# Batch loops written out, and the quantised last stage shared between VectorE and ScalarE

## The chip, the cores and the metric

The kernel runs on one core of a Trainium2 chip. The metric is the device time of one execution, from three runs of the kernel before.

## The reference

Two decoder layers on x of 8 batches x 512 tokens x 256 features (float32), with a plain layer norm (`norm`, no scale or bias) ahead of each of six parts:

```python
x = x + attention(norm(x))        # L0: causal, 16 heads of 16, q, k, v through silu
x = x + cross_attention(norm(x), ctx, mask)          # L0: masked, 16 heads
x = x + experts(norm(x))          # L0: 8 experts, the best one for each token
x = x + retention_and_ffn(norm(x))                   # L1
x = x + cross_attention(norm(x), ctx)                # L1: no mask
x = x + quantised_product(norm(x), weight)           # L1: the last stage

def quantised_product(x, weight):                    # weight: 256 x 256
    w_scale = mean(abs(weight)) + 1e-8
    w_int = clip(round(weight / w_scale), -1, 1)
    a_scale = max(abs(x), axis=-1) + 1e-8            # one for each token
    a_int = clip(round(x / a_scale * 127), -128, 127)
    return (a_int @ w_int.T) * (w_scale * a_scale / 127)
```

## The kernel before

All of x (8 x 512 x 256) stays in SBUF as `x_res`, 4 tiles of 128 tokens a batch. Each attention is a projection phase (`phase_project`), a core phase (`phase_core`) and a last part that the core phase emits for the stage that follows: `OutputStage`, `RouteStage` or, after the third attention, `BitStage`, which is the last stage here. Each engine has its own program; they are ordered by semaphores alone.

**The batch loops.** In the projection, retention and core phases batches 0 and 1 are written out, batches 2 to 5 are a hardware loop (`Fori`) of two rounds with two batches in each, and batches 6 and 7 are written out again. In projection and retention the generator `pipelined` makes this loop; in `phase_core` each of the five engines has its own (lines L899, L1001, L1148, L1213, L1261). So each engine takes one branch back, from the end of batch 3 to the start of batch 4. In a core phase PE computes scores for the row maxima (L1041, line of DVE's maxima: L1228 in the masked cores, L1231 in the last), the transposed scores for ACT's exponentials (L1080, L1163) and the sums over the values (L1067). Three banks hold the scores, so PE can't go more than three score tiles ahead of DVE.

**The last stage.** For each batch `Output.products` (PE, L1337) multiplies the attention by its output weights into two of four banks, and `Output.sums` (DVE, L1347) adds them to x. Then come statistics (`Norm.statistics`: L206, L209, L211), the reciprocal root on POOL (L215), normalisation (`Norm.apply`, L221), the row maximum (L2169), three small steps, the scaling (L2177), rounding by adding and subtracting a large constant in two passes (L2180, L2190), all on DVE; eight transposes on PE (L2104), two copies on ACT (L2129), the product with the integer weights (PE, L2112), and the update of x (DVE, L2151), which ACT's queue then stores (L2120). On DVE the order within batch b is: normalise b, quantise b, update b - 1, sums and statistics of b + 1, last rounding pass of b. On PE the order is: output products of b + 1, transposes of b, integer product of b. The stage is straight code already (`unrolled`).

Of the kernel before, what the change touches and what calls it, by code (L numbers as in the profile page):

```python
# [10 lines left out]
ACT = mybir.ActivationFunctionType  # L11
# [3 lines left out]
P = 128  # L15
# [94 lines left out]
def batches(eng):  # L110


    for par in ALLX:
        yield 0, par, par
    with eng.Fori(1, B // 2) as it:
        for par in ALLX:
            yield it, par, it * 2 + par


def pipelined(eng):  # L120


    for par in ALLX:
        yield 0, par, par, par == 0, 2
    with eng.Fori(1, B // 2 - 1) as it:
        for par in ALLX:
            yield it, par, it * 2 + par, False, 2
    for par in ALLX:
        yield B // 2 - 1, par, B - 2 + par, False, 1 - par
# [569 lines left out]
def phase_core(k, tag, scale, project, follow, causal=False, mask=None, clear=False):  # L699
# [6 lines left out]
    with Phase(k, tag) as ph:  # L706
# [43 lines left out]
        with nc.Block() as block:  # L750
# [130 lines left out]
            @block.sync  # L881
            def _(sp):
                for done in before_core["stored"]:
                    sp.wait_ge(*done)
                sp.wait_ge(k.cleared, CLEARED[tag])
                if mask is not None:
                    sp.dma_start(raw_k[0][:, :, :], mask[1][0].rearrange("(i p) t -> p i t", p=P)).then_inc(s_raw0, 16)
                load_values(0, 0)
                if mask is not None:
                    load_mask(1, 1)  # L890
                load_half(0, 1, 1)
                load_half(1, 1, 1)
# [6 lines left out]
                with sp.Fori(1, B // 2 - 1) as it:  # L899
                    for par in ALLX:  # L900
                        sp_batch(it, par, it * 2 + par)
                sp_batch(B // 2 - 1, 0, B - 2, left=1)

            @block.gpsimd
            def _(pool):
# [95 lines left out]
                with pool.Fori(1, B // 2 - 1) as it:  # L1001
# [18 lines left out]
            def _(pe):  # L1020
# [127 lines left out]
                with pe.Fori(1, B // 2 - 1) as it:  # L1148
# [7 lines left out]
            def _(act):  # L1156
# [56 lines left out]
                with act.Fori(1, B // 2 - 1) as it:  # L1213
# [7 lines left out]
            def _(dve):  # L1221
# [36 lines left out]
                    maxima(u, 0, 0)  # L1258
                batch(0, 0, 0)
                batch(0, 1, 1)  # L1260
                with dve.Fori(1, B // 2 - 1) as it:  # L1261
                    for par in ALLX:
                        batch(it, par, it * 2 + par)
                batch(B // 2 - 1, 0, B - 2)
# [768 lines left out]
class BitStage:  # L2033


    def __init__(self, k, w, w_out, b_out, result):
        nc, ph = k.nc, Phase(k, "bit", "right")
        self.k, self.nc, self.ph, self.w, self.result = k, nc, ph, w, result
        self.out = Output(ph, w_out, b_out)
        self.out.atT = [ph.sb(f"atT{j}", [P, KC, N]) for j in range(ATTN_BUFS)]  # L2040
        self.norm = Norm(ph, "ln", EPS_X)
        self.wf = ph.sb("w", [P, KC, D])
        self.ident16, self.ones = ph.sb("ident16", [P, P], BF16), ph.sb("ones", [P, P])
        self.s_w, self.s_c = ph.sem("weights"), ph.sem("constants")

    def load_weights(self, sp):
# [2 lines left out]

    def constants(self, pool):  # L2050
        self.nc.gpsimd.memset(self.ones[:, :], 1.0).then_inc(self.s_c, 1)
        self.nc.gpsimd.tensor_copy(self.ident16[:, :], self.k.ident[:, :]).then_inc(self.s_c, 1)

    def power(self, pool, b):
# [5 lines left out]
    def emit(self, block, core):  # L2060
# [9 lines left out]
        xn, q = ph.two("xn", [P, TB, D]), ph.two("q", [P, TB, D])  # L2070
        a, inv, factor = ph.two("a", [P, TB]), ph.two("inv", [P, TB]), ph.two("factor", [P, TB])
        qi, qT = ph.two("qi", [P, TB, D], BF16), ph.two("qT", [P, KC, N], BF16)
        s_ws, s_wp = ph.sem("weight_steps"), ph.sem("weight_sum")
        s_xn, s_a, s_ae, s_inv, s_fac, s_q = (ph.pair(x) for x in ("xn", "amax", "amax_eps", "inverse", "factor", "quant_steps"))
        s_round = ph.pair("rounded")
# [8 lines left out]
        def _(pe):  # L2084
# [4 lines left out]
            pe.wait_ge(s_c, 2)  # L2089
# [4 lines left out]
            pe.wait_ge(*core["quads"])  # L2094
            pe.sem_inc(k.left, 1)
            for it, par, b, first, left in unrolled(pe):
                if left and not first:
                    attn_out.products(pe, b + 1)
                pe.wait_ge(s_qi[par], it + 1)

                pe.wait_ge(*before(s_qT, it, par, KC))
                for c in range(KC):
                    for i in range(TB):
                        last = nc.tensor.transpose(t_bank[c][:, i * P:(i + 1) * P], qi[par][:, i, c * P:(c + 1) * P], ident16[:, :])  # L2104
                last.then_inc(s_t[par], 1)
# [29 lines left out]
        def _(dve):  # L2135
# [19 lines left out]
            attn_out.sums(dve, 0)  # L2155
            wait_apart(ph, dve, attn_out.s_x[0], TB)
            norm.statistics(dve, 0, 0, src(0))
# [6 lines left out]
            step(nc.vector.tensor_scalar(wscale[:, :], wscale[:, :], 1.0 / 127.0, None, ALU.mult))  # L2164
            assert n[0] == WSTEPS
            for it, par, b, first, left in unrolled(dve):
                norm.apply(dve, par, it, src(b), lambda i: xn[par][:, i, :], s_xn[par])
                dve.wait_ge(s_xn[par], it * TB + TB)
                nc.vector.tensor_reduce(a[par][:, :], xn[par][:, :, :], AX.X, ALU.max, apply_absolute_value=True).then_inc(s_a[par], 1)  # L2169
                dve.wait_ge(s_a[par], it + 1)  # L2170
                nc.vector.tensor_scalar_add(a[par][:, :], a[par][:, :], 1e-8).then_inc(s_ae[par], 1)
                dve.wait_ge(s_ae[par], it + 1)
                nc.vector.reciprocal(inv[par][:, :], a[par][:, :]).then_inc(s_inv[par], 1)
                nc.vector.tensor_scalar(factor[par][:, :], a[par][:, :], wscale[:, :], None, ALU.mult).then_inc(s_fac[par], 1)
                dve.wait_ge(s_inv[par], it + 1)
# [3 lines left out]
                dve.wait_ge(s_q[par], it * TB + TB)  # L2179
                nc.vector.tensor_scalar(q[par][:, :, :], q[par][:, :, :], ROUND, ROUND + 127.0, ALU.add, ALU.min).then_inc(s_round[par], 1)  # L2180
                if not first:
                    update(*prior(it, par), b - 1)
                if left:
                    nit, npar = after(it, par)
                    attn_out.sums(dve, b + 1)
                    wait_apart(ph, dve, attn_out.s_x[npar], nit * TB + TB)
                    norm.statistics(dve, npar, nit, src(b + 1))
                dve.wait_ge(s_round[par], it + 1)
                dve.wait_ge(s_t[par], it)
# [71 lines left out]
```

## Time and profile before

| | us |
|---|---|
| median of 3 runs | 2690.97 (2690.39 to 2696.52) |
| the profiled execution, its own time | 2688.92 |
| its span, first to last instruction | 2687.2 |
| PE, DVE, ACT, POOL busy | 2294.4, 1523.9, 1246.2, 739.9 |

The span is 1.7 us shorter than the profiled execution's own time. The core phases run from 184 to 558, from 727 to 1247 and from 2163 to 2574 us of the span; the last stage runs from about 2575 us to the end at 2687.2 us. Engine names are PE (TensorE), PEld (its weight loads), DVE (VectorE), ACT (ScalarE), POOL (GpSimd) and SP (SyncE); a q behind a name is the engine's sequencer.

### The profile page before, as it was taken

The numbers are of one execution on the slowest core, as the hardware profiler recorded it, in microseconds if no ns is written. First come the engines' busy times: TensorE is split into PE (matmuls) and PEld (weight loads), VectorE is DVE, ScalarE is ACT, GpSimd is POOL, SyncE is SP. The second block draws the span as 40 slices with busy tenths as digits, with TensorE's granted clock in tenths as the row PEclk, the third lists the DMA queues.
The fourth block names the chain that finished last, engine by engine and source line by source line (L and its number), as shares of the span: only waits on it lengthen the run. The fifth ranks groups of instructions, "written<-read, shape, count | busy, mean of one in ns | idle before, by whom it ended". The sixth has DMA issues, their size and how long they took to land. (4 is left out here: it accounts for less than half of the span.)

```text
span 2687.2 us, 44354 instructions
## 1 busy us (share of the span) xinstructions
PE 2294.4 (85%) x12420; PEld 1208.0 (45%) x12469; DVE 1523.9 (57%) x4218; ACT 1246.2 (46%) x1914; POOL 739.9 (28%) x900
## 2 busy tenths in 40 slices
PE   7968979979789999999629999389996979999965
PEld 3423434456423333334529999256664612222233
DVE  6766757725567766773600000346644578878857
ACT  4635546525546665664103333123322747767730
POOL 4550112213533222212040000454442432212221
PEclk9978989998879999998759999699998979999987
DMA  3474565435854454523555554210002775646331
GB/s 129 156 199 106 134 150 126 120 110 169 262 141 103 118 125 116 128 94 113 196 183 187 182 176 156 79 33 0 0 0 74 253 199 117 149 100 139 105 104 54
DMA packets 218994, 341.87 MB, mean 127 GB/s; under 512 B 42052, under 2 KB 141892, under 8 KB 209476
## 3 DMA queue, kind: packets, MB, share of 16 engines
q1 hardware_dynamic: 186804, 272.61, 37.5%
q10 hardware_dynamic: 28944, 58.86, 6.5%
q0 software_dynamic: 3072, 8.39, 1.0%
q8 instruction: 71, 1.16, 0.2%
q14 instruction: 103, 0.84, 0.1%
HBM read 226.02 MB, written 111.80 MB: 126 GB/s over the span
## 5 line engine op out<-in xcount | busy, mean ns | idle before, releaser
L1163 ACT ACTIVATE core_probs<-core_t 128x1024 f32<-128x1024 f32 (+3 forms) x768 | 684.9, 915 | 412.4 <-PE core_t L1083 187.7
L1041 PE MATMUL core_s<-core_ks,core_qs 96*128 96x512 bf16 (+3 forms) x1536 | 514.1, 374 | 78.6 <-issue 37.5
L1080 PE MATMUL core_t<-core_qs,core_ks 99*128 99x512 bf16 (+3 forms) x1536 | 485.1, 361 | 28.6 <-DMA core_qs<-core_maxrow 24.2
L1228 DVE CUSTOM_DVE_ANT_0 core_scratch<-core_s,core_add_q 128x512 f32<-128x512 f32 x512 | 341.8, 690 | 152.3 <-PE core_s L1041 140.3
L1041 PEld LDWEIGHTS core_s<-core_ks,core_qs 96*128 96x128 bf16 x1536 | 147.1, 99 | 510.1 <-DVE core_rowmax L1228 232.7
L1067 PE MATMUL core_o<-core_probs,core_vs 128*32 128x512 f32 (+3 forms) x3072 | 371.5, 556 | 1.0 <-ACT core_probs L1163 0.9
L1231 DVE TENSOR_REDUCE core_rowmax<-core_s 128x1 f32<-128x512 f32 x512 | 325.3, 683 | 67.2 <-PE core_s L1041 60.4
L1228 DVE CUSTOM_DVE_ANT_0 core_scratch<-core_s,core_ahead_q 128x128 f32<-128x128 f32 (+3 forms) x512 | 236.7, 487 | 116.6 <-PE core_s L1041 100.4
L949 POOL CAST core_maxpart<-core_rowmax 128x16 bf16<-128x16 f32 x96 | 19.0, 198 | 861.8 <-issue 386.2
L1080 PEld LDWEIGHTS core_t<-core_qs,core_ks 99*128 99x128 bf16 x1536 | 147.7, 99 | 155.4 <-issue 30.5
L1786 DVE TENSOR_TENSOR moe_y<-moe_bank,moe_b 128x256 f32<-128x256 f32 x39 | 16.6, 425 | 323.9 <-PE moe_bank L1727 323.9
L1083 PE MATMUL core_t<-core_one_k,core_neg_ident 128*128 128x512 bf16 x464 | 178.2, 384 | 0.0
L879 POOL TENSOR_TENSOR core_turned<-core_turned,core_over 128x512 f32<-128x512 f32 x96 | 121.9, 1272 | 144.8 <-DMA core_over<-attn_recips 140.7
L335 POOL TENSOR_TENSOR proj_parts<-proj_rest,proj_parts 128x512 bf16<-128x512 f32 x96 | 121.8, 1298 | 111.0 <-ACT proj_parts L497 110.5
L1715 PE MATMUL moe_bank<-moe_xT,moe_w1t 128*128 128x128 f32 x1248 | 148.2, 278 | 2.9 <-DMA moe_w1t<-in_moe_w 2.5
L1715 PEld LDWEIGHTS moe_bank<-moe_xT,moe_w1t 128*128 128x128 f32 x1248 | 147.6, 194 | 5.7 <-issue 3.1
L1727 PE MATMUL moe_bank<-expert_w,moe_hidT 128*128 x624 | 141.0, 379 | 0.0
L1753 ACT ACTIVATE moe_xT<-moe_bank 128x256 f32<-128x256 f32 x39 | 15.0, 384 | 242.6 <-PE moe_bank L1704 242.6
L1067 PEld LDWEIGHTS core_o<-core_probs,core_vs 128*32 128x32 f32 x3072 | 60.9, 108 | 137.9 <-issue 76.4
L1727 PEld LDWEIGHTS moe_bank<-expert_w,moe_hidT 128*128 128x128 f32 x624 | 115.6, 190 | 14.2
L1899 PE MATMUL ret_bank<-ret_w,ret_g 128*128 128x256 f32 x512 | 115.6, 385 | 0.8 <-ACT ret_g L1947 0.8
L590 DVE TENSOR_TENSOR proj_rest<-proj_qk,proj_parts 128x512 f32<-128x512 f32 x96 | 79.6, 846 | 63.1 <-ACT proj_parts L492 59.0
(228 smaller groups left out, 3197.0 us busy)
## 6 DMA issues: line engine op xcount, KB each, us to landing
moe_w1t<-in_moe_w ACTq DMA_DIRECT2D x39, 1024.0 KB, 4.9
qk_split<-proj_parts SPq DMA_DIRECT2D x96, 384.0 KB, 3.0
v_heads<-proj_v SPq DMA_DIRECT2D x24, 1024.0 KB, 6.6
core_vs<-v_heads SPq DMA_DIRECT2D x24, 1024.0 KB, 10.7
core_over<-attn_recips SPq DMA_DIRECT2D x96, 256.0 KB
attn_turned<-core_turned SPq DMA_DIRECT2D x96, 256.0 KB, 6.9
core_qs<-qk_split SPq DMA_DIRECT2D x48, 384.0 KB, 5.7
core_ks<-qk_split SPq DMA_DIRECT2D x48, 384.0 KB, 8.2
```

Source lines behind the costliest of these rows:

```text
L335: nc.gpsimd.tensor_tensor(parts[par][:, s, m, part_at(s, 2), :], rest[j][:, :], parts[par][:, s, m, part_at(s, 1), :], ALU.subtract).then_ ...
L879: nc.gpsimd.tensor_tensor(turned[pb][q][:, :], turned[pb][q][:, :], over[q % 2][:, :], ALU.mult).then_inc(s_norm, 1)
L1041: nc.tensor.matmul(s_bank[slot_of(u) % RING_BANKS][:, 0:n], qs[par][0:SROWS, h, i * P:(i + 1) * P], ks[par][0:SROWS, h, 0:n], start=True, ...
L1067: last = nc.tensor.matmul(o_bank[j * VW:(j + 1) * VW, c0:N], vs[par][:, kt, (4 * q + j) * VW:(4 * q + j + 1) * VW], probs[s % 2][:, j, c0: ...
L1080: last = nc.tensor.matmul(out, ks[par][0:MROWS, h, kt * P:(kt + 1) * P], qs[par][0:MROWS, h, c0:N], start=True, stop=not masked)
L1083: last = nc.tensor.matmul(out, neg_ident[:, :], one_k[par][:, kt, :], start=False, stop=True)
L1163: nc.scalar.activation(probs[s % 2][:, 2 * pair:2 * pair + 2, c0:N], t_bank[pair][:, :, c0:N], ACT.Exp, scale=scale).then_inc(s_exp[pair], 1)
L1228: nc.vector.tensor_tensor_reduce(out=scratch[slot_of(u) % RING_BANKS][:, 0:n], in0=bank[:, 0:n], in1=add, scale=1.0, scalar=-3.0e38, op0=A ...
L1231: nc.vector.reduce_max(out, bank[:, 0:n], AX.X).then_inc(s_max, 1)
L1715: last = nc.tensor.matmul(ps[1 + 2 * par + half][:, f * P:(f + 1) * P], w1t[par][:, c, at:at + P], xT[par][:, c, :], start=(c == 0), stop= ...
L1727: last = nc.tensor.matmul(ps[5 + par][:, 0:D], hidT[par][:, c, :], k.w2[:, ds(e, 1), c, :], start=(c == 0), stop=(c == FC - 1))
L1899: last = nc.tensor.matmul(ps[6 + i // 2][:, (i % 2) * D:(i % 2 + 1) * D], g[:, f, i * P:(i + 1) * P], w2[:, f, :], start=(f == 0), stop=(f ...
```

## The change

It has two parts. The loops over batches 2 to 5 become Python loops, so that all eight batches are straight code with constants in place of registers; the loop over expert tiles stays a hardware loop. Shown is the generator and one engine of `phase_core`; the other four and the unused `batches` are changed in the same way.

In the last stage ACT takes the subtraction of the mean (`deviations`), the scaling with the rounding constant added, and the pass that subtracts the constant and writes the integers. DVE no longer normalises: it takes the maximum of the deviations and multiplies it by the reciprocal root afterwards. Sums and statistics of the next batch move to the head of DVE's batch (`front`), both rounding clamps become one pass, and PE's output products are those of batch b + 2 instead of b + 1.

```diff
 def pipelined(eng):
-    with eng.Fori(1, B // 2 - 1) as it:
+    for it in range(1, B // 2 - 1):
         for par in ALLX:
             yield it, par, it * 2 + par, False, 2
...
-                with dve.Fori(1, B // 2 - 1) as it:
+                for it in range(1, B // 2 - 1):
                     for par in ALLX:
                         batch(it, par, it * 2 + par)
...
+        self.nc.gpsimd.memset(self.add_round[:, :], ROUND).then_inc(self.s_c, 1)
+        self.nc.gpsimd.memset(self.less_round[:, :], -ROUND).then_inc(self.s_c, 1)
...
         @block.tensor
             for it, par, b, first, left in unrolled(pe):
-                if left and not first:
-                    attn_out.products(pe, b + 1)
+                if left == 2:
+                    attn_out.products(pe, b + 2)
                 pe.wait_ge(s_qi[par], it + 1)
...
         @block.scalar
+            def deviations(b, it, par):
+                act.wait_ge(s_mm[par], it + 1)
+                act.wait_ge(s_q[par], it * TB)
+                for i in range(TB):
+                    xi = k.x[:, ds(b * TB + i, 1), :].rearrange("p a d -> p (a d)")
+                    nc.scalar.activation(dev[par][:, i, :], xi, ACT.Identity, bias=minus_mean[par][:, i:i + 1]).then_inc(s_dev[par], 1)
...
+            act.wait_ge(s_c, 4)
+            deviations(0, 0, 0)
             for it, par, b, first, left in unrolled(act):
+                act.wait_ge(s_by[par], it + 1)
+                act.wait_ge(s_qi[par], it)
+                for i in range(TB):
+                    nc.scalar.activation(q[par][:, i, :], dev[par][:, i, :], ACT.Identity, bias=self.add_round[:, :],
+                                         scale=by[par][:, i:i + 1]).then_inc(s_q[par], 1)
+                if left:
+                    deviations(b + 1, *after(it, par))
+                act.wait_ge(s_round[par], it + 1)
+                act.wait_ge(s_t[par], it)
+                nc.scalar.activation(qi[par][:, :, :], q[par][:, :, :], ACT.Identity, bias=self.less_round[:, :]).then_inc(s_qi[par], 1)
                 if not first:
                     store(b - 1, *prior(it, par))
...
         @block.vector
+            def front(b, it, par):
+                attn_out.sums(dve, b)
+                wait_apart(ph, dve, attn_out.s_x[par], it * TB + TB)
+                norm.statistics(dve, par, it, src(b))
+                dve.wait_ge(s_dev[par], it * TB)
+                nc.vector.tensor_scalar(minus_mean[par][:, :], norm.mv[par][:, :, 0], -1.0, None, ALU.mult).then_inc(s_mm[par], 1)
...
             for it, par, b, first, left in unrolled(dve):
-                norm.apply(dve, par, it, src(b), lambda i: xn[par][:, i, :], s_xn[par])
-                nc.vector.tensor_reduce(a[par][:, :], xn[par][:, :, :], AX.X, ALU.max, apply_absolute_value=True).then_inc(s_a[par], 1)
...
+                if left:
+                    front(b + 1, *after(it, par))
+                dve.wait_ge(s_dev[par], it * TB + TB)
+                nc.vector.tensor_reduce(big[par][:, :], dev[par][:, :, :], AX.X, ALU.max, apply_absolute_value=True).then_inc(s_amax[par], 1)
+                dve.wait_ge(s_amax[par], it * 4 + 1)
+                dve.wait_ge(norm.s_rstd[par], it + 1)
+                nc.vector.tensor_tensor(a[par][:, :], big[par][:, :], norm.rstd[par][:, :], ALU.mult).then_inc(s_amax[par], 1)
...
-                for i in range(TB):
-                    nc.vector.tensor_scalar(q[par][:, i, :], xn[par][:, i, :], inv[par][:, i:i + 1], 127.0, ALU.mult, ALU.mult).then_inc(s_q[par], 1)
-                nc.vector.tensor_scalar(q[par][:, :, :], q[par][:, :, :], ROUND, ROUND + 127.0, ALU.add, ALU.min).then_inc(s_round[par], 1)
+                nc.vector.scalar_tensor_tensor(out=by[par][:, :], in0=inv[par][:, :], scalar=127.0, in1=norm.rstd[par][:, :],
+                                               op0=ALU.mult, op1=ALU.mult).then_inc(s_by[par], 1)
                 if not first:
                     update(*prior(it, par), b - 1)
-                if left:
-                    attn_out.sums(dve, b + 1)
-                    norm.statistics(dve, npar, nit, src(b + 1))
-                nc.vector.tensor_scalar(qi[par][:, :, :], q[par][:, :, :], ROUND, -128.0, ALU.subtract, ALU.max).then_inc(s_qi[par], 1)
+                dve.wait_ge(s_q[par], it * TB + TB)
+                nc.vector.tensor_scalar(q[par][:, :, :], q[par][:, :, :], ROUND + 127.0, ROUND - 128.0, ALU.min, ALU.max).then_inc(s_round[par], 1)
```

## Rows read from the trace of the kernel before

**Rows 1.** Windows of one batch's 32 exponentials (L1163): us, ACT busy, PEclk, DMA share.
```profile
381.60:432.90 51.30, 21.69 (x32) 0.90 0.54 127
...
476.40:521.10 44.70, 21.91 (x32) 0.96 0.46 119
943.30:1004.40 61.10, 32.78 (x32) 1.00 0.52 125
1004.40:1070.80 66.40, 32.78 (x32) 0.97 0.48 115
...
1132.00:1193.20 61.20, 32.79 (x32) 1.00 0.36 96
...
2378.50:2435.20 56.70, 31.32 (x32) 0.91 0.48 114
...
2482.70:2530.50 47.80, 31.27 (x32) 1.00 0.41 110
```

**Rows 2.** DVE's timeline where batch 4 begins: start, us, idle before.
```profile
392.59 0.29 DVE L1228 CUSTOM_DVE_ANT_0 core_scratch<-core_s,core_ahead_q 128x128 f32<-128x128 f32 x1 [9.78 <-issue]
...
1010.62 0.69 DVE L1228 CUSTOM_DVE_ANT_0 core_scratch<-core_s,core_add_q 128x512 f32<-128x512 f32 x1 [4.96 <-issue]
...
2386.25 1.29 DVE L1231 TENSOR_REDUCE core_rowmax<-core_s 128x1 f32<-128x512 f32 x2 [6.57 <-issue]
```

**Rows 3.** Windows of one batch's L449 in a projection: us, PE, PEld, PEclk, DMA.
```profile
2086.60:2098.60 12.00, 3.59 (x16) 3.01 (x16) 1.00 0.81 281
2098.60:2110.70 12.10, 3.62 (x16) 3.04 (x16) 1.00 0.71 238
```

**Rows 4.** The page's third part, queues that fetch instructions: packets, MB, share.
```profile
q8 instruction: 71, 1.16, 0.2%
q14 instruction: 103, 0.84, 0.1%
```

**Rows 5.** DVE's timeline over one batch of the last stage: start, us, idle before.
```profile
2633.75 1.38 DVE L221 TENSOR_SCALAR bit_xn<-x_res,bit_ln_mean_var,bit_ln_rstd 128x256 f32<-128x256 f32 x4 [0.90 <-POOL bit_ln_rstd L215]
2635.17 1.22 DVE L2169 TENSOR_REDUCE bit_a<-bit_xn 128x4 f32<-128x1024 f32 x1
2636.42 0.17 DVE L2171 TENSOR_SCALAR bit_a<-bit_a 128x4 f32<-128x4 f32 x1
...
2636.84 1.14 DVE L2177 TENSOR_SCALAR bit_q<-bit_xn,bit_inv 128x256 f32<-128x256 f32 x4
...
2638.63 1.65 DVE L2151 SCALAR_TENSOR_TENSOR x_res<-bit_y,bit_factor,x_res 128x256 f32<-128x256 f32 x4
...
2641.93 0.75 DVE L1347 TENSOR_TENSOR x_res<-x_res,bit_sum 128x256 f32<-128x256 f32 x2 [0.97 <-PE bit_sum L1337]
...
2644.79 0.17 DVE L211 TENSOR_SCALAR bit_ln_var_eps<-bit_ln_mean_var 128x4 f32<-128x4 f32 x1
2644.88 0.69 DVE L2190 TENSOR_SCALAR bit_qi<-bit_q 128x1024 bf16<-128x1024 f32 x1
```

**Rows 6.** PE's timeline in the last stage: integer products of batches 0, 4, 7.
```profile
2597.97 1.89 PE L2112 MATMUL bit_y<-bit_wi,bit_qT 128*128 128x256 bf16 x8 [1.18 <-ACT bit_qT L2129]
...
2647.43 1.89 PE L2112 MATMUL bit_y<-bit_wi,bit_qT 128*128 128x256 bf16 x8 [1.18 <-ACT bit_qT L2129]
...
2680.11 1.89 PE L2112 MATMUL bit_y<-bit_wi,bit_qT 128*128 128x256 bf16 x8 [1.18 <-ACT bit_qT L2129]
```

**Rows 7.** Window of L1337 alone: us, PE busy, PEld busy, PEclk, DMA share.
```profile
2597.90:2680.10 82.20, 29.32 (x96) 23.77 (x96) 0.75 0.17 58
```

**Rows 8.** ACT's groups by shape: instructions, busy us, mean ns of one, idle before.
```profile
L1163 ACT ACTIVATE core_probs<-core_t 128x1024 f32<-128x1024 f32 x576 | 574.3, 1022 | 346.6 <-PE core_t L1083 187.7 <-PE core_t L1080 88.1 <-PE core_t L1085 68.9
L1767 ACT ACTIVATE moe_hidT<-moe_bank,moe_b 128x128 f32<-128x128 f32 x312 | 84.8, 391 | 3.5 <-PE moe_bank L1715 3.5
...
L487 ACT ACTIVATE proj_qk<-proj_bank,proj_small 128x512 f32<-128x512 f32 x64 | 44.0, 687 | 54.3 <-PE proj_bank L382 54.3
...
L472 ACT ACTIVATE proj_xnT<-proj_bank 128x512 f32<-128x512 f32 x48 | 26.0, 593 | 4.7 <-PE proj_bank L363 4.7
```

More of the change, by code:

```diff
@@ L114, in batches @@
         yield 0, par, par
-    with eng.Fori(1, B // 2) as it:
+    for it in range(1, B // 2):
         for par in ALLX:
@@ L898, in _ @@
                 sp_batch(0, 1, 1)
-                with sp.Fori(1, B // 2 - 1) as it:
+                for it in range(1, B // 2 - 1):
                     for par in ALLX:
@@ L1000, in _ @@
                 batch(0, 1, 1)
-                with pool.Fori(1, B // 2 - 1) as it:
+                for it in range(1, B // 2 - 1):
                     for par in ALLX:
@@ L1147, in _ @@
                 batch(0, 1, 1)
-                with pe.Fori(1, B // 2 - 1) as it:
+                for it in range(1, B // 2 - 1):
                     for par in ALLX:
@@ L1212, in _ @@
                 batch(0, 1, 1)
-                with act.Fori(1, B // 2 - 1) as it:
+                for it in range(1, B // 2 - 1):
                     for par in ALLX:
@@ L1260, in _ @@
                 batch(0, 1, 1)
-                with dve.Fori(1, B // 2 - 1) as it:
+                for it in range(1, B // 2 - 1):
                     for par in ALLX:
@@ L2043, in __init__ @@
         self.ident16, self.ones = ph.sb("ident16", [P, P], BF16), ph.sb("ones", [P, P])
+        self.add_round, self.less_round = ph.sb("add_round", [P, 1]), ph.sb("less_round", [P, 1])
         self.s_w, self.s_c = ph.sem("weights"), ph.sem("constants")
@@ L2069, in emit @@
         wsum, wscale, winv = ph.sb("wsum", [P, 1]), ph.sb("wscale", [P, 1]), ph.sb("winv", [P, 1])
-        xn, q = ph.two("xn", [P, TB, D]), ph.two("q", [P, TB, D])
+        dev, q = ph.two("dev", [P, TB, D]), ph.two("q", [P, TB, D])
         a, inv, factor = ph.two("a", [P, TB]), ph.two("inv", [P, TB]), ph.two("factor", [P, TB])
+        minus_mean, big, by = ph.two("minus_mean", [P, TB]), ph.two("big", [P, TB]), ph.two("by", [P, TB])
         qi, qT = ph.two("qi", [P, TB, D], BF16), ph.two("qT", [P, KC, N], BF16)
         s_ws, s_wp = ph.sem("weight_steps"), ph.sem("weight_sum")
-        s_xn, s_a, s_ae, s_inv, s_fac, s_q = (ph.pair(x) for x in ("xn", "amax", "amax_eps", "inverse", "factor", "quant_steps"))
-        s_round = ph.pair("rounded")
+        s_mm, s_dev, s_fac = (ph.pair(x) for x in ("minus_mean", "deviation", "factor"))
+        s_amax, s_by, s_q, s_round = (ph.pair(x) for x in ("amax_steps", "scale", "quant_steps", "rounded"))
         s_qi, s_t, s_qT, s_y, s_x, s_st = (ph.pair(x) for x in ("quantised", "turned", "qT", "product", "x_updated", "stored"))
@@ L2088, in _ @@
             attn_out.products(pe, 0)
-            pe.wait_ge(s_c, 2)
+            pe.wait_ge(s_c, 4)
             pe.wait_ge(s_ws, 1)
@@ L2154, in _ @@
             src = lambda b: (lambda i: k.x[:, ds(b * TB + i, 1), :].rearrange("p a d -> p (a d)"))
-            attn_out.sums(dve, 0)
-            wait_apart(ph, dve, attn_out.s_x[0], TB)
-            norm.statistics(dve, 0, 0, src(0))
+            def front(b, it, par):
[4 more added lines that the diff above has]
+                nc.vector.tensor_scalar(minus_mean[par][:, :], norm.mv[par][:, :, 0], -1.0, None, ALU.mult).then_inc(s_mm[par], 1)
+            front(0, 0, 0)
             dve.wait_ge(s_wp, 1)
@@ L2166, in _ @@
             for it, par, b, first, left in unrolled(dve):
-                norm.apply(dve, par, it, src(b), lambda i: xn[par][:, i, :], s_xn[par])
-                dve.wait_ge(s_xn[par], it * TB + TB)
-                nc.vector.tensor_reduce(a[par][:, :], xn[par][:, :, :], AX.X, ALU.max, apply_absolute_value=True).then_inc(s_a[par], 1)
-                dve.wait_ge(s_a[par], it + 1)
-                nc.vector.tensor_scalar_add(a[par][:, :], a[par][:, :], 1e-8).then_inc(s_ae[par], 1)
-                dve.wait_ge(s_ae[par], it + 1)
@@ L2173, in _ @@
-                nc.vector.reciprocal(inv[par][:, :], a[par][:, :]).then_inc(s_inv[par], 1)
-                nc.vector.tensor_scalar(factor[par][:, :], a[par][:, :], wscale[:, :], None, ALU.mult).then_inc(s_fac[par], 1)
-                dve.wait_ge(s_inv[par], it + 1)
-                for i in range(TB):
-                    nc.vector.tensor_scalar(q[par][:, i, :], xn[par][:, i, :], inv[par][:, i:i + 1], 127.0, ALU.mult, ALU.mult).then_inc(s_q[par], 1)
-                dve.wait_ge(s_q[par], it * TB + TB)
@@ new lines, in _ @@
+                nc.vector.tensor_tensor(a[par][:, :], big[par][:, :], norm.rstd[par][:, :], ALU.mult).then_inc(s_amax[par], 1)
+                dve.wait_ge(s_amax[par], it * 4 + 2)
+                nc.vector.tensor_scalar_add(a[par][:, :], a[par][:, :], 1e-8).then_inc(s_amax[par], 1)
+                dve.wait_ge(s_amax[par], it * 4 + 3)
+                nc.vector.reciprocal(inv[par][:, :], a[par][:, :]).then_inc(s_amax[par], 1)
+                nc.vector.tensor_scalar(factor[par][:, :], a[par][:, :], wscale[:, :], None, ALU.mult).then_inc(s_fac[par], 1)
@@ L2181, in _ @@
+                dve.wait_ge(s_amax[par], it * 4 + 4)
+                dve.wait_ge(s_q[par], it * TB)
+                nc.vector.scalar_tensor_tensor(out=by[par][:, :], in0=inv[par][:, :], scalar=127.0, in1=norm.rstd[par][:, :],
+                                               op0=ALU.mult, op1=ALU.mult).then_inc(s_by[par], 1)
                 if not first:
                     update(*prior(it, par), b - 1)
-                if left:
-                    nit, npar = after(it, par)
-                    attn_out.sums(dve, b + 1)
-                    wait_apart(ph, dve, attn_out.s_x[npar], nit * TB + TB)
-                    norm.statistics(dve, npar, nit, src(b + 1))
@@ L2188, in _ @@
-                dve.wait_ge(s_round[par], it + 1)
-                dve.wait_ge(s_t[par], it)
-                nc.vector.tensor_scalar(qi[par][:, :, :], q[par][:, :, :], ROUND, -128.0, ALU.subtract, ALU.max).then_inc(s_qi[par], 1)
+                dve.wait_ge(s_q[par], it * TB + TB)
+                nc.vector.tensor_scalar(q[par][:, :, :], q[par][:, :, :], ROUND + 127.0, ROUND - 128.0, ALU.min, ALU.max).then_inc(s_round[par], 1)
             update(B // 2 - 1, 1, B - 1)
```

## The prediction, made before the changed kernel ran

> **What bounds the kernel now.** No engine is busy for the whole span, so I read stages. The first view is the windows of one batch's exponentials in each core phase [rows 1]. The batches last 44.7, 61.2 and 47.8 us; but batch 4, the first after the branch back, lasts 51.30, 66.40 and 56.70 us with the same 32 exponentials and the same ACT busy time. The second is DVE's timeline at those places [rows 2]: it stands still for 9.78, 4.96 and 6.57 us, "issue", that is, with nothing in the trace to wait for. PE can be only three score tiles ahead of DVE and ACT follows PE, so all three stop. The third is a projection, where batch 2 takes 12.00 us and batch 4, with the branch in it, 12.10 us [rows 3]: there the branch costs nothing that can be seen.
>
> The last stage I read batch by batch. From the integer product of batch 0 to that of batch 7 it takes 2680.11 - 2597.97 = 82.14 us, 11.7 us for each of seven batches [rows 6]. DVE's timeline has two waits in a batch, 0.90 us for POOL's root and 0.97 us for PE's output products [rows 5]; the rest is back to back. So DVE sets the pace. PE works 29.32 us of these 82.20 on output products, 4.89 us for each of six [rows 7], and much of the rest it waits for DVE's integers.
>
> **The loops written out.** On each engine this removes three branches back from the core phases and four from the projection and retention phases; batches 2 to 5 get constants, and lose their register instructions. What is a branch worth? I take the excess of batch 4 over batch 6, which is straight code: 51.30 - 44.70 = 6.6, 66.40 - 61.20 = 5.2, 56.70 - 47.80 = 8.9, together 20.7 us [rows 1]. The DVE waits alone give 21.3 us [rows 2]. The two differ because the first core has some slack, and because PE's granted clock falls behind the wait (0.91 over that batch in the last core, 1.00 in batch 6), which costs a little more. Bounds: 16.5 us if in each core no more than 4.96, 6.57 and some 5 us come back; 24 us if all of DVE's wait does and the 2.3 us which the last core lost beyond it (8.9 - 6.57). I take 20.7. The register work I put at nothing: a looped batch of the second core takes 61.10 us, a straight one 61.20 [rows 1]. The branches in projection and retention I put at nothing too [rows 3].
>
> What does straight code cost? More code is fetched. The fetching queues moved 2 MB in this execution, 0.3% of the DMA engines' time [rows 4]; and batches 6 and 7, straight already, run at the loop's pace. So nothing, if the fetch stays ahead.
>
> **The last stage, part by part.** DVE loses the normalisation (1.38 us a batch), the scaling (1.14) and one pass of 0.69 us; it gains three small steps of 0.17 to 0.2 us, the minus of the mean, the product of maximum and root, and `by` [rows 5]. ACT gains nine instructions a batch. The trace has none of their shape, so I build them: a copy of 512 elements takes 593 ns, with a bias of one value per partition 687, so a bias adds 94 ns; 1024 elements without one take 1022, so 256 elements less save 0.21 us [rows 8]. A `deviations` instruction of 256 elements is 0.48 us alone. In a row they overlap: the 312 of L1767, 391 ns each, fill 84.8 us, 272 ns each [rows 8], and 128 more elements make that 0.38. I take 0.42, 1.7 us for four. The scaling reads a second value per partition, 94 ns more: 2.1 us for four. The pass over 1024 elements: 1022 + 94 ns and a little, 1.15 us. Bounds for one instruction of 256 elements: 0.38, and 0.69, which is a longer one with a bias. No table is loaded for them: L487 is an Identity with bias as well, and comes between copies and exponentials without one.
>
> The memsets of two constants run on POOL long before the stage, in the shadow of the core phase. The loads of the attention for batches 6 and 7 wait on SP for output products 2 and 3, which now come earlier; a new wait there isn't due. The store of batch b - 1 stands on ACT's queue between the integer pass and the copies, where ACT would wait for PE's transposes in any case.
>
> **Which chain is left.** DVE alone would need about 8 us a batch. But the products of batch b + 2 stand ahead of the transposes of b on PE, and DVE adds them at once at the head of batch b + 1. The ring over two batches, from the end of integer product b - 1:
> - output products of b + 2: 4.89 us [rows 7]
> - second pair of sums, statistics, variance on DVE: 2644.88 - 2641.93 = 2.95, and 0.17 for the mean: 3.1 [rows 5]
> - maximum of b + 1 and the small steps: 2636.84 - 2635.17 = 1.67, and two more at 0.2: 2.07 [rows 5]
> - ACT: scaling 2.1, deviations of b + 2 1.7 (DVE's update of 1.65 and clamp of 0.69 lie beside them), integer pass 1.15
> - from there to the end of the next integer product, as now: 2647.43 + 1.89 - 2644.88 - 0.69 = 3.75 [rows 5, 6]
>
> Together 18.76 us for two batches, 9.4 for one. Three such rounds are 56.3; the last batch has no output products left and takes update 1.65 + clamp 0.69 + 1.15 + 3.75 = 7.2. So batch 0 to 7 takes 63.5 us in place of 82.1, a gain of 18.6. Ahead of it batch 0 gets longer: out go 1.38 + 1.14 + 0.69 + 0.69 us of DVE work, in come 0.17 + 0.4 of small steps and ACT's 2.1 + 1.7 + 1.15, 1.6 us more. What follows the last product is as before. Net gain 17.0 us.
>
> Bounds: with 0.69 us for each of ACT's eight a round is 1.7 us longer and the start too, 6.8 us in all; with 0.38 it is 0.8 shorter, 3.2 us in all. Output products lay between 29.3 / 6 and what PE's weight loads in the same window allow, 23.77 / 6 = 4.0 [rows 7], as PE's clock is granted (0.75 in the mean): up to 2.8 us over three rounds, either way. So the stage gains 8 to 23 us.
>
> **The sum.** 2687.2 - 20.7 - 17.0 = 2649.5 us of span, 2651.2 for the profiled execution (1.7 more, as before). That execution was 2.05 us under the median of the runs; the same gain of 37.7 from the median of 2690.97 gives 2653.3. Bounds: a gain of 24.5 to 47 us, 2644 to 2666.5.
>
> **Rivals.**
> 1. *The branch is not what DVE waits for,* and the wait stays where it is, as a fetch at that point of the code. Only the stage gains: 2690.97 - 17.0 = 2674. Against it: straight batches show no such wait at the same point [rows 1].
> 2. *ACT is too dear.* If each of its eight instructions of 256 elements took 1.0 us, as one of 1024 does without a bias [rows 8], the scaling would grow by 1.9 and the deviations by 2.3 us a round: 4.2 x 3 and 4.2 at the start, 17 us, all that the stage gains. 2690.97 - 20.7 = 2670. Against it: price follows length in the rows. The Trainium skill ("ScalarE: Activation LUTs", Rules for kernel authors) speaks for it: additions and products belong on VectorE, not ScalarE. For one instruction the trace agrees: 1.14 / 4 = 0.29 us on DVE [rows 5] against the 0.42 to 0.51 worked out above. By that rule alone the move would lose; it doesn't weigh that ACT is idle here and DVE is not.
> 3. *Slower: straight code runs dry.* In the second round of a loop some engines may run code that they already hold; straight code is fetched once for every batch. If PE or DVE then waits at fetches as DVE does at its branch, 7.1 us on average [rows 2], the gain of 37.7 is gone after 5.3 waits, two in each core phase; with four in each it is 12 x 7.1 - 37.7 = 47 us slower, 2738. Against it: the pace of batches 6 and 7 [rows 1]. The Trainium skill ("Runtime: NRT & Kernel Launch", Instruction fetch mechanics) has fetch run ahead in straight code and a far branch stop it; by that rule this rival falls, and the trace agrees so far, with 9.78, 4.96 and 6.57 us at three branches.
>
> **How the numbers follow.** Forecast 0.84, rival 1 0.04, rival 2 0.07, rival 3 0.03, both gains missing 0.02. I predict the forecast's 2653 us. Its bounds, 2644 to 2666, are the range: it leaves out the 0.16 of the other cases and little of its own. 0.3% is 8 us, about what can be told from no change here; the forecast and rivals 1 and 2 are faster by more: 0.95; same 0.02; slower 0.03.
>
> **What would show it.** Batch 4 in the three cores as long as batch 6, and no wait of DVE over 1 us there; elsewhere in the cores the same batch times. In the last stage integer products 9.4 us apart, alternating a little, with DVE waiting for output products or for ACT; ACT's groups of four at 1.7 and 2.1 us; the last integer product about 17 us earlier against the stage's start. The prediction is wrong if new "issue" waits appear in batches 2 to 5, if ACT's instructions take over 0.7 us, or if PE's products delay the transposes by more than the ring allows.

## The result, and the profile after

The changed kernel takes 2650.68 us in the median of four runs (2645.61 to 2655.29), the kernel before 2690.68 beside it (2685.72 to 2696.52): a ratio of 0.9845, 95% interval 0.9825 to 0.9866. The prediction was 2653.0 us. The profiled execution took 2654.93 us, with a span of 2653.2; it lies 4.25 us above the median of its runs, where that of the kernel before lies 1.76 us under its own. So of the 40.0 us between the medians the two profiles show 34.0.

Windows of one batch's exponentials in the profile after: batch 4 and batch 6 of the first core phase, batch 4 of the second and the third (the first, second and third core from here on). They answer to [rows 1].

```profile
381.90:427.55 45.65, 21.86 (x32) 0.93 0.64 143
472.40:516.35 43.95, 21.86 (x32) 0.96 0.45 117
1059.10:1120.25 61.15, 32.75 (x32) 1.00 0.51 125
2418.80:2466.40 47.60, 31.22 (x32) 1.00 0.57 133
```

Batch 4 has lost 5.65, 5.25 and 9.10 us; in the last two cores it is as long as the straight batches always were, and in the first within 2 us. DVE's waits of [rows 2] are gone without a successor: no row of DVE with "issue" over 1 us is left in the three cores. The queues that fetch instructions, on the page of the profile (packets, MB, share), against [rows 4]:

```profile
q8 instruction: 88, 1.44, 0.2%
q14 instruction: 98, 0.80, 0.1%
```

In the last stage PE's timeline has the integer products of batches 0, 4 and 7 at these starts:

```profile
2583.15 1.89 PE L2116 MATMUL bit_y<-bit_wi,bit_qT 128*128 128x256 bf16 x8 [1.18 <-ACT bit_qT L2153]
...
2618.94 1.89 PE L2116 MATMUL bit_y<-bit_wi,bit_qT 128*128 128x256 bf16 x8 [1.18 <-ACT bit_qT L2153]
...
2646.09 1.89 PE L2116 MATMUL bit_y<-bit_wi,bit_qT 128*128 128x256 bf16 x8 [1.18 <-ACT bit_qT L2153]
```

From 0 to 7 it is 62.94 us, against the 82.14 of [rows 6]. The seven intervals are 8.74, 9.43, 8.43, 9.19, 8.99, 10.46 and 7.70 us. ACT's timeline over one batch shows the moved work:

```profile
2603.19 2.07 ACT L2141 ACTIVATE bit_q<-bit_dev,bit_add_round,bit_by 128x256 f32<-128x256 f32 x4 [1.92 <-DVE bit_by L2212]
2605.17 1.29 ACT L2128 ACTIVATE bit_dev<-x_res,bit_minus_mean 128x256 f32<-128x256 f32 x3
2606.03 0.38 ACTq L2132 DMA_DIRECT2D out_x<-x_res  x1
2606.37 0.49 ACT L2128 ACTIVATE bit_dev<-x_res,bit_minus_mean 128x256 f32<-128x256 f32 x1
2606.77 1.13 ACT L2147 ACTIVATE bit_qi<-bit_q,bit_less_round 128x1024 bf16<-128x1024 f32 x1
```

Scaling, deviations and the integer pass stand back to back, 2.07, some 1.7 and 1.13 us, and ACT still waits 1.92 us for DVE's `by`. DVE in the same batch, which answers to [rows 5]:

```profile
2603.32 1.66 DVE L2175 SCALAR_TENSOR_TENSOR x_res<-bit_y,bit_factor,x_res 128x256 f32<-128x256 f32 x4 [0.16 <-PE bit_y L2116]
2605.29 0.69 DVE L2217 TENSOR_SCALAR bit_q<-bit_q 128x1024 f32<-128x1024 f32 x1 [0.32 <-ACT bit_q L2141]
2605.90 0.74 DVE L1347 TENSOR_TENSOR x_res<-x_res,bit_sum 128x256 f32<-128x256 f32 x2
2607.31 0.75 DVE L1347 TENSOR_TENSOR x_res<-x_res,bit_sum 128x256 f32<-128x256 f32 x2 [0.67 <-PE bit_sum L1337]
```

DVE now waits a little for each of the others: 0.16 and 0.67 us for PE, 0.32 for ACT. In the 62.94 us from product 0 to product 7 DVE is busy for 46.25, ACT for 38.96 and PE for 36.75 us. No engine is full; the pace is the ring, that is, the closed chain of dependences through all three.

### The profile page after: what moved, and what is told of

It reads as the page before. It is cut to its first block and busy times, and to the rows that moved or that the text cites. A ratio compares the mean times of both kernels' runs of the same rounds, so it can differ in the third digit from the quotient of the medians.

```text
span 2653.2 us, 40832 instructions
## 1 busy us (share of the span) xinstructions
PE 2287.4 (86%) x12468; PEld 1202.7 (45%) x12469; DVE 1502.6 (57%) x4170; ACT 1282.1 (48%) x1986; POOL 736.8 (28%) x902
## 5 line engine op out<-in xcount | busy, mean ns | idle before, releaser
L1163 ACT ACTIVATE core_probs<-core_t 128x1024 f32<-128x1024 f32 (+3 forms) x768 | 684.4, 915 | 410.5 <-PE core_t L1083 186.1
L1041 PE MATMUL core_s<-core_ks,core_qs 96*128 96x512 bf16 (+3 forms) x1536 | 512.3, 373 | 61.5 <-issue 39.7
L1041 PEld LDWEIGHTS core_s<-core_ks,core_qs 96*128 96x128 bf16 x1536 | 146.8, 98 | 491.9 <-DVE core_rowmax L1228 217.1
L1083 PE MATMUL core_t<-core_one_k,core_neg_ident 128*128 128x512 bf16 x512 | 195.5, 382 | 0.0
L1890 PE MATMUL ret_bank<-ret_hT,ret_w 128*128 128x512 f32 x256 | 113.0, 595 | 2.8 <-ACT ret_g L1947 2.8
```

Of the source, the lines that this page charges most:

```text
L1041: nc.tensor.matmul(s_bank[slot_of(u) % RING_BANKS][:, 0:n], qs[par][0:SROWS, h, i * P:(i + 1) * P], ks[par][0:SROWS, h, 0:n], start=True, ...
L1083: last = nc.tensor.matmul(out, neg_ident[:, :], one_k[par][:, kt, :], start=False, stop=True)
L1163: nc.scalar.activation(probs[s % 2][:, 2 * pair:2 * pair + 2, c0:N], t_bank[pair][:, :, c0:N], ACT.Exp, scale=scale).then_inc(s_exp[pair], 1)
```

## The experiments

Each has runs of the kernel before beside it (e1 to e4 share theirs, so do e5 to e8, and e11 and e12), 2687.8 to 2690.9 us in the median, and its ratio is against those. "Batch 4" is the time from the first exponential of batch 4 to the first of batch 5 in the three cores; "0 to 7" is the time between the integer products of batches 0 and 7. Both come from the starts of instructions in the trace of one execution of each kernel.

| run | edit | median, us | ratio (95%) | batch 4, us | 0 to 7, us |
|---|---|---|---|---|---|
| before | | 2690.68 | | 51.27, 66.39, 56.70 | 82.14 |
| after | | 2650.68 | 0.9845 (0.9825 to 0.9866) | 45.65, 61.17, 47.62 | 62.94 |
| e1 | loops alone | 2670.75 | 0.9921 (0.9899 to 0.9942) | 44.47, 61.17, 47.61 | 81.67 |
| e2 | stage alone | 2673.18 | 0.9932 (0.9910 to 0.9953) | 50.37, 66.30, 56.07 | 63.61 |
| e3 | DVE's core loop alone | 2668.76 | 0.9926 (0.9908 to 0.9944) | 42.23, 61.17, 47.67 | 81.45 |
| e4 | all loops but DVE's core loop | 2691.81 | 1.0009 (0.9996 to 1.0022) | 51.38, 68.96, 58.93 | 81.73 |
| e5 | the changed kernel again | 2650.35 | 0.9854 (0.9829 to 0.9879) | 46.16, 61.17, 47.94 | 63.01 |
| e6 | products one batch ahead | 2710.02 | 1.0072 (1.0047 to 1.0096) | | 119.51 |
| e7 | deviations ahead of the scaling | 2650.53 | 0.9857 (0.9832 to 0.9883) | | 59.98 |
| e8 | deviations twice | 2657.32 | 0.9876 (0.9849 to 0.9902) | | 69.93 |
| e9 | scaling back on DVE | 2643.74 | 0.9833 (0.9798 to 0.9867) | | 59.07 |
| e10 | before, loads later | 2660.48 | 0.9890 (0.9869 to 0.9912) | 43.79, 62.41, 51.29 | 83.09 |
| e11 | after, loads later | 2643.97 | 0.9834 (0.9811 to 0.9857) | 48.92, 61.17, 47.61 | 63.19 |
| e12 | e9 with loads later | 2643.23 | 0.9850 (0.9820 to 0.9879) | 42.91, 61.17, 47.61 | 58.69 |

**The two halves.** e1 writes out the loops and keeps the old stage; e2 takes the new stage and keeps the loops.

> All batch loops written out, the last stage as before. If the two halves of the change are independent and DVE's branch back is what the loops cost, this gives 18 to 21 us: about 2670 us, a ratio near 0.993, with batch 4 of the three cores at about 45, 61 and 48 us and the last stage unchanged at 82 us from the first to the last integer product. Rival: the loops' part depends on the new last stage or is mostly chance between runs; then the ratio stays above 0.997.

> The new last stage alone, all loops as before. Independent halves: 17 us gained, about 2673 us, a ratio near 0.9936; DVE waits of 5 to 10 us with no cause in the trace at the start of batch 4 in each core as before; 63 us from the first to the last integer product. Rival: if the stage's gain came from the shorter program or its fetches, the stage here would be slower than 63 us.

They add up: 0.9921 x 0.9932 = 0.9854, beside 0.9845 and 0.9854 for the whole change in two sets of runs.

**Whose branch?** e3 is the kernel before with one loop written out, DVE's in the core phases, and e4 the kernel before with all of them written out but that one. The edit of e3:

```diff
-                with dve.Fori(1, B // 2 - 1) as it:
+                for it in range(1, B // 2 - 1):
```

> Only DVE's loop in the core phase is written out; the other four engines and the projection and retention keep theirs, and the last stage is as before. If the cost is DVE's branch alone, nearly the whole loop gain is here: 17 to 21 us, about 2671 us, batch 4 at 45, 61 and 48 us. Rival: if the register instructions or the branches of the other engines matter, or the engines only waited for each other's branch, at most half of it, 2680 us or more, and batch 4 keeps 3 us or more of its excess.

> The counterpart: SP, POOL, PE and ACT have their core loops written out, and the projection and retention loops are written out on all engines; DVE's core loop is kept. If the cost is DVE's branch alone: nothing gained, about 2690 us, a ratio within 0.003 of 1, batch 4 still 6, 5 and 9 us too long. Rival: if the other engines' register work or branches share in the cost, 5 to 15 us faster.

One line gives all that the loops give (0.9926 beside 0.9921), and the others without it give nothing that can be told from noise. DVE's timeline in e4 at the head of batch 4:

```profile
392.86 0.29 DVE L1228 CUSTOM_DVE_ANT_0 core_scratch<-core_s,core_ahead_q 128x128 f32<-128x128 f32 x1 [10.03 <-issue]
...
1009.74 0.69 DVE L1228 CUSTOM_DVE_ANT_0 core_scratch<-core_s,core_add_q 128x512 f32<-128x512 f32 x1 [6.87 <-issue]
...
2388.27 0.69 DVE L1231 TENSOR_REDUCE core_rowmax<-core_s 128x1 f32<-128x512 f32 x1 [9.41 <-issue]
```

The waits of [rows 2] are there again, with straight code on every other engine. They are 5.0 us longer in all than in the kernel before, so e4 alone could hide a gain of that size in the other loops; e1 beside e3 shows none.

**The changed kernel again.**

> The changed kernel once more, for comparison with the next three on the same chip: about 2651 us, a ratio near 0.985.

Two sets of runs of one kernel differ by 0.33 us in the median; single runs spread over 10 us. The first core's batches 1 to 6 lie anywhere between 42 and 46.5 us in the traces of e1, e3, e5 and the changed kernel, and its phase, from the first to the last exponential, took 345.0, 336.8, 340.7 and 340.5 us there, with DVE's code the same. So one trace of this phase is no measure under some 8 us.

**Is it the lead of two batches, or the moved work?** e6 is the changed kernel with only the lead taken away.

```diff
-                if left == 2:
-                    attn_out.products(pe, b + 2)
+                if left and not first:
+                    attn_out.products(pe, b + 1)
```

> The changed kernel with PE's output products of b + 1 instead of b + 2 at the head of batch b, as before the change. If the ring of dependences over two batches sets the pace, it now closes over one batch: about 18.8 us for each of six batches instead of 9.0, some 55 us slower than the changed kernel, about 2706 us, slower than the kernel before. Rival: if DVE's own work of about 8 us a batch sets the pace, only the wait for 4.9 us of products is added, at most 5 us a batch: 14 us a batch, some 30 us slower, about 2680 us.

The stage gets slower than it was before the change: intervals of 18.01 to 19.31 us, and 7.70 for the last. PE's timeline shows how:

```profile
2622.10 1.89 PE L2116 MATMUL bit_y<-bit_wi,bit_qT 128*128 128x256 bf16 x8 [1.18 <-ACT bit_qT L2153]
2623.78 5.46 PE L1337 MATMUL bit_sum<-bit_wo,bit_atT 128*128 128x256 f32 x16
2639.11 1.03 PE L2108 MATMUL bit_t<-bit_ident,bit_qi 128*128 128x128 bf16 x8 [9.86 <-ACT bit_qi L2147]
```

PE makes its output products behind the integer product, DVE's sums and statistics follow, then ACT's nine instructions, then PE's transposes, after a wait of 9.86 us: the whole ring in every batch. In the changed order the chain of a batch is longer than before; only the second batch in flight makes it pay. Two things lengthen it, the work on ACT and the sums at the head of DVE's batch, which now wait for these products before the maximum; no run takes them apart.

**What does ACT cost in the ring?** Both are edits of the changed kernel. e7 swaps ACT's order, so that the deviations of batch b + 1 no longer stand between the scaling and the integer pass of b; e8 does each deviation twice, the first time into a spare tile.

```diff
+                if left:
+                    deviations(b + 1, *after(it, par))
                 act.wait_ge(s_by[par], it + 1)
...
-                if left:
-                    deviations(b + 1, *after(it, par))
                 act.wait_ge(s_round[par], it + 1)
```

> ACT's deviations of b + 1 moved ahead of its scaling of b, into the time in which ACT waits 1.9 to 2.9 us for DVE's factors. By the ring, the 1.7 us of the deviations leave it and the clamp of 0.69 comes in: 17.7 instead of 18.8 us for two batches, 2 to 4 us less over the stage, about 2648 us; the first to the last integer product at about 60.5 instead of 62.9 us. Rival: if DVE's or PE's own work sets the pace, nothing, 62.9 us.

```diff
                 for i in range(TB):
+                    nc.scalar.activation(spare[par][:, i, :], xi, ACT.Identity, bias=minus_mean[par][:, i:i + 1]).then_inc(s_spare[par], 1)
                     nc.scalar.activation(dev[par][:, i, :], xi, ACT.Identity, bias=minus_mean[par][:, i:i + 1]).then_inc(s_dev[par], 1)
```

> Each deviation instruction done twice (the first into a spare tile), so ACT works 1.7 us more in each batch. By the ring it stands on the path once in two batches and once at the start: about 0.85 us a batch, 5 us, and 1.7 us at the start, together some 7 us, about 2658 us; 68 us from the first to the last integer product. Rival: if ACT has room to spare and DVE or PE sets the pace, less than 2 us.

Both moved as the ring has it. Without the deviations in the chain the stage is 62.94 - 59.98 = 3.0 us shorter, three rounds of 1.0; a round of two batches takes 17.1 to 17.6 us, with 17.7 forecast. The median of the runs, 2650.53 beside 2650.35 us, doesn't show it. With twice the work every second interval is 12.05 us and the others 8.5 to 8.9: 7.0 us more in all, 2.3 for a round, where 1.7 was forecast. A round of e8 takes 20.6 to 20.9 us, close to 18.76 + 1.7; it is the changed kernel that runs a little faster than its ring, 18.4 us in the mean. ACT is idle for much of the stage, but its groups lie in the ring, once in two batches.

**Need the scaling be on ACT?** e9, from the changed kernel, puts it back on DVE, ahead of the clamp, with the update behind it, and leaves deviations and integer pass on ACT.

```diff
-                    nc.scalar.activation(q[par][:, i, :], dev[par][:, i, :], ACT.Identity, bias=self.add_round[:, :],
-                                         scale=by[par][:, i:i + 1]).then_inc(s_q[par], 1)
...
+                    nc.vector.tensor_scalar(q[par][:, i, :], dev[par][:, i, :], by[par][:, i:i + 1], ROUND, ALU.mult, ALU.add).then_inc(s_q[par], 1)
```

> The changed kernel with the scaling taken back to DVE (four instructions of 0.29 us ahead of the clamp, the update behind it); ACT keeps deviations and integer pass. The ring over two batches shrinks to 4.9 + 3.1 + 2.1 + 1.2 + 0.7 + 1.15 + 3.75 = 16.9 us, 8.4 a batch, but DVE's own work grows from about 8.0 to 9.2 us a batch and becomes the pace: about 62 us from the first to the last integer product, as in the changed kernel within 1.5 us, and about 2650 us. Rival: if only the ring counts, 57 us, 6 us faster than the changed kernel.

The stage is 3.9 us shorter than the changed kernel's. DVE's timeline from one maximum to the next:

```profile
2600.98 1.21 DVE L2196 TENSOR_REDUCE bit_big<-bit_dev 128x4 f32<-128x1024 f32 x1
...
2603.03 1.14 DVE L2212 TENSOR_SCALAR bit_q<-bit_dev,bit_by 128x256 f32<-128x256 f32 x4
2604.21 0.69 DVE L2214 TENSOR_SCALAR bit_q<-bit_q 128x1024 f32<-128x1024 f32 x1
2604.82 1.65 DVE L2170 SCALAR_TENSOR_TENSOR x_res<-bit_y,bit_factor,x_res 128x256 f32<-128x256 f32 x4
...
2610.05 1.21 DVE L2196 TENSOR_REDUCE bit_big<-bit_dev 128x4 f32<-128x1024 f32 x1
```

9.07 us without a wait: DVE is full and sets the pace, as that theory had it. It went wrong in its total (about 62), since the first six intervals are 8.95 us in the mean and not 9.2, and the last is 5.41 us, where there are no products and sums left. 1.14 us more a batch on DVE cost less than the 2.07 us out of the ring gave.

**Why is DVE's branch dear?** In the trace of before the 16 DMA engines are full while DVE waits. In the first wait, of 9.78 us, they moved this (busy share in tenths in 40 slices of the window, then queue: packets, MB, share of 16 engines; a share over 100% counts packets that end behind the window). The last two lines are the same queue in the second and the third wait:

```profile
DMA  9499297393991692990499398791997997997998
...
q1 hardware_dynamic: 515, 1.85, 101.4%
q14 instruction: 1, 0.01, 0.5%
...
core_vs<-v_heads SPq DMA_DIRECT2D x1, 1024.0 KB, 14.2
...
q1 hardware_dynamic: 161, 0.90, 103.4%
...
q1 hardware_dynamic: 213, 1.16, 98.6%
```

SP issues the next keys, queries and values (up to 1 MB each) just there. e10 is the kernel before with one line more, which holds SP's second half of the loads, and what stands behind it on SP's queue, until DVE is some groups into the next batch: past its branch where there is one, but in the other batches as well.

```diff
                 if left == 2:
                     sp.wait_ge(s_t[1], nth * STEPS + STEPS)
+                    sp.wait_ge(s_max, nth * UNITS + UNITS + AHEAD + 4)
                     load_half(1, nth + 2, par)
```

> The kernel before with one edit: SP issues the loads of a core phase's next keys and values only when VectorE is some groups into the written-out part that follows its branch, so that the 16 DMA engines are not full of data while VectorE fetches the instructions behind its branch. Theory A: the branch is dear because its instruction fetch queues behind those loads. Then VectorE's idle times behind batch 3's last group (9.78, 4.96 and 6.57 us in the trace of before) shrink to 1 to 2 us each, the batches after them come out near 44.5, 61.2 and 47.6 us as in the kernels without VectorE's loop, and the time falls by some 15 to 20 us, to about 2673 us (ratio about 0.994). Theory B: the branch costs the same whatever moves beside it. Then the waits stay at 5 to 10 us and the time at 2690 us (ratio 0.999 to 1.003); if the later loads come too late for the phase's first batches, it is over that.

DVE's waits, in its timeline (line numbers are one higher here):

```profile
378.66 0.29 DVE L1229 CUSTOM_DVE_ANT_0 core_scratch<-core_s,core_ahead_q 128x128 f32<-128x128 f32 x1 [2.55 <-issue]
...
987.35 0.69 DVE L1229 CUSTOM_DVE_ANT_0 core_scratch<-core_s,core_add_q 128x512 f32<-128x512 f32 x1 [2.46 <-issue]
...
2357.43 2.49 DVE L1232 TENSOR_REDUCE core_rowmax<-core_s 128x1 f32<-128x512 f32 x4 [2.58 <-issue]
```

2.55, 2.46 and 2.58 us instead of 9.78, 4.96 and 6.57, and the DMA engines in the first of them (376.1 to 378.7 us); the last line is from the second:

```profile
DMA  0000004000000000000000000000000000000000
...
q14 instruction: 1, 0.01, 1.2%
...
q14 instruction: 1, 0.01, 0.8%
```

One packet of instructions starts through idle engines within 0.5 us, and DVE moves 2.1 us behind its start. The third wait shows the same: one packet, nothing else, and DVE 2.2 us behind it. In the kernel before DVE stops at 392.59 - 9.78 = 382.81 us, and the one packet of instructions in its wait starts in the window of 389.7 to 389.8 us, 6.9 us later (the share is large because the window is 0.1 us):

```profile
q14 instruction: 1, 0.01, 52.8%
```

DVE moves at 392.59, 2.8 us behind it. In the other two waits the last packet starts in the windows of 1008.0 to 1008.1 and 2383.5 to 2383.6 us, 2.6 and 2.7 us ahead of DVE's start. So the branch itself costs about 2.5 us, not the 1 to 2 of the forecast, and what was above it was the packet's time behind the loads. Batch 4 keeps part of its excess, 51.29 us in the third core. The kernel gained 28 us, more than the 15 to 20 forecast and more than the waits themselves (13.7): the other batches of the first core are shorter as well, its phase 16.4 us in all. Why they are isn't shown; the new line moves the loads in each of the first six batches, so it needn't have to do with the branch.

**The loads later in the changed kernel.** e11 and e12 add the same line to the changed kernel and to e9.

> The changed kernel with the later loads. There is no branch left for them to clear, but in the changed kernel's core 0 TensorE waits 2.4 to 3.8 us in every batch for the rows of core_maxrow, a small transfer that is issued on SP's queue behind the loads. Theory: the small transfer is late because the 16 DMA engines are full of those loads. Then these waits shrink to about 1.5 us, core 0's phase falls from 340.5 to about 331 us as in the run with the later loads alone, the other two phases and the last stage stay (491.5, 376.2 and 97.7 us), and the time falls by some 8 us to about 2642 us (ratio about 0.982). Rival: what later loads gave was the branch alone; then the time stays at 2650 us (ratio 0.985), or rises if they come too late for a batch.

> The later loads in the version that has the scaling back on VectorE. The two gains lie in different stages and should add up: about 8 us less in core 0's phase than the version without them, so about 2637 us (ratio about 0.980) and the fastest of all. If the later loads give nothing without a branch, about 2644 us (ratio 0.983).

Neither is settled. Their medians are 6.7 and 0.5 us under those of the kernels that they start from, inside the intervals. In e11 PE's timeline still has two waits for the maxima's rows:

```profile
363.63 0.61 PE L1081 MATMUL core_t<-core_qs,core_ks 99*128 99x512 bf16 x1 [3.60 <-DMA core_qs<-core_maxrow]
...
413.08 0.61 PE L1081 MATMUL core_t<-core_qs,core_ks 99*128 99x512 bf16 x1 [4.06 <-DMA core_qs<-core_maxrow]
```

The changed kernel has five of 2.4 to 3.8 us there. So with the later loads some of them are gone and two are as long; the first core's phase is 336.1 us, not the forecast 331, against 336.8 to 345.0 in the four traces above. The forecast was wrong on the queue: the small transfer is issued by ACT (L1183), not by SP behind the loads. SP's queue still fills the DMA engines ahead of both waits, 97% in the 8.6 us before the first one's end and 79% in the 4.1 us before the second's. Whether that is what makes the transfer late stays open. e9, e11 and e12 can't be told apart in time; each has a lower median than the changed kernel, with intervals that overlap.

## Why the prediction was right, step by step

- *Loops, 20.7 us.* The three phases, from the first to the last exponential, went from 347.4, 494.8 and 384.2 to 340.5, 491.5 and 376.2 us: 18.2 us in this trace, 16.5 in e5's, 21.9 in e3's and 13.8 in e1's, by the first core's spread. The bounds were 16.5 to 24. The medians of e1 and e3 are 18.7 and 20.7 us under the kernel before. The forecast per core, 6.6, 5.2 and 8.9, came as 6.9, 3.3 and 7.9; in the second core batch 4 gave back its 5.2, but batch 0 was 1.9 us longer.
- *Register work and the other branches at nothing.* e4 wrote out every loop but one: 1.0009; e1 beside e3 adds the same loops: 0.9921 beside 0.9926. Right, within a few us.
- *More code to fetch at nothing.* 0.24 MB more through two queues, and no new "issue" wait of DVE; PE has three long ones ahead of L1041 in both traces, 37.5 and 39.7 us in all. Right.
- *ACT's prices, 1.7, 2.1 and 1.15 us.* Measured 1.70, 2.07 and 1.13 to 1.15. Prices from rows of another length and another operand were enough.
- *The ring, 18.76 us for two batches and 7.2 for the last.* Measured 18.17, 17.62 and 19.45, and 7.70; 0 to 7 is 62.94 us against 63.5. e7 and e8 each changed one term of it, e6 closed it over one batch in place of two, and the stage followed.
- *The start, 1.6 us longer.* From the last exponential to the first integer product, 25.93 became 27.72 us: 1.8 (26.75 in e5, 28.58 in e2).
- *The net of the stage, 17.0 us.* From the last exponential to the end, 115.1 became 97.7 us: 17.4. The lower bound of 8 us was added up loosely: 17.0 - 6.8 - 2.8 is 7.4.
- *What is left.* 37.7 us were forecast for the span, and 34.0 came in this trace: 18.2 + 17.4 less 1.7 us in the stretches ahead of and between the phases, where only the loops of projection and retention changed (the longest of them, 941.0 us, took 945.1 here and 939.7 in e5). That the median came within 2.3 us of the forecast is in part luck: single runs spread over nearly 10 us.

Rival 1, that the wait is a fetch at that point of the code and stays, fell with e1 and e3; it was nearer to the cause than I gave it credit for, since a fetch it is, but one that only the branch asks for. Rival 2, ACT too dear, fell by ACT's rows. The Trainium skill's rule in its page "ScalarE: Activation LUTs" (Rules for kernel authors), that additions and products belong on VectorE, is not refuted by that: e9's trace shows a shorter stage with the scaling on VectorE, 59.07 against 62.94 us. Rival 3, straight code running dry, fell with the rows of DVE and PE.

What the prediction lacked is the cause behind its first term. It took 20.7 us as the price of a branch. The size was right because it was read off the batches themselves, not because the cause was known; e10 shows that most of it, 13.7 of 21.3 us of waits, was the price of loads issued at the same moment, and that one line on SP's queue gives back 28 us with the loops as they are. That was to be read from the trace of before: the three waits differ (9.78, 4.96, 6.57 us) though the branch is the same, and the DMA engines are full in each.

## What to carry to other kernels

When an engine stands still with nothing to wait for, look what the DMA engines do in that window and who issued it: here the instruction fetch shared them. Moving work to an idle engine can lengthen the chain of a batch; here the new order paid only with a second batch in flight (e6). Write down the ring, and price each station by rows of like shape. Then try each moved part by itself, since here one of the three was better left where it was.

## What the runs showed of the hardware

- A branch back cost DVE about 2.5 us with idle DMA engines (2.46 to 2.58), and 5 to 10 us with full ones; the last packet of instructions started 2.1 to 2.2 us ahead of DVE's next instruction in the three waits of e10, and 2.6 to 2.8 us ahead in the nine of the kernel before, e2 and e4. The Trainium skill ("Runtime: NRT & Kernel Launch", Instruction fetch mechanics) has a taken branch out of the fetched window wait for a DMA fetch of its target; the trace agrees, with a packet of instructions in each wait, and adds that this fetch is late when data fills the DMA engines: 6.9 us against 0.4 us behind DVE's stop in the first wait.
- The same branches on the other engines, and those of the projection and retention loops, cost nothing that can be seen: with DVE's core loop alone written out, batch 4 lasts 61.17 and 47.67 us in the second and third core, as the straight batches do (e3; also e4: 1.0009, and [rows 3]). Why DVE's core loop alone pays was not tried; a run with a smaller body would tell whether its size decides.
